# Maxima ahead of scores in PE's attention steps: a cross-attention and expert kernel on one core

**Trace summary.** One profiled execution on the slowest core, in us unless ns is written; L12 is line 12 of the kernel. 1 busy time (PEld: TensorE's weight loads), 2 busy tenths in 40 slices (PEclk: granted clock), 3 DMA queues, 4 the chain that ended last, 5 costly groups with the idle time before them and its releaser, 6 DMA issues.

```text
span 516.1 us, 10341 instructions
## 1 busy us (share of the span) xinstructions
PE 369.4 (72%) x2913; PEld 208.4 (40%) x2921; DVE 307.4 (60%) x422; ACT 224.3 (43%) x403; POOL 73.4 (14%) x264
## 2 busy tenths in 40 slices
PE   0744400254877788788878778789844999999996
PEld 0543300011222222222222222119833788888886
DVE  5304210399798898989898984000257747465653
ACT  1000140000678778877778788880011333232321
POOL 7000000001132322322232322110000000000000
PEclk9855555555699999999999999996565899999999
DMA  7994391100000010000000000200000011110201
GB/s 238 273 394 156 91 151 45 32 0 6 21 2 24 1 25 1 22 4 18 7 11 15 4 1 10 80 1 1 0 0 0 1 43 43 42 42 10 73 0 41
DMA packets 31088, 24.92 MB, mean 48 GB/s; under 512 B 7457, under 2 KB 28129, under 8 KB 30925
## 3 DMA queue, kind: packets, MB, share of 16 engines
q1 hardware_dynamic: 27837, 20.28, 13.4%
q10 hardware_dynamic: 2816, 3.42, 3.1%
q0 software_dynamic: 400, 0.77, 0.8%
HBM read 19.21 MB, written 5.11 MB: 47 GB/s over the span
## 4 chain that ended last, share of the span: by engine, by line
PE 55%; DVE 10%; SPq 8%; DMA 8%; issue 7%; ACT 6%; POOL 3%; POOLq 1%; DVEq 1%; ACTq 0%
PE PS L694 15%; PE PS L799 13%; PE PS L810 8%; PE PS L659 6%; PE PS L678 6%; DVE max_all L937 5%; ACT ctx_all L547 5%; SPq L248 5%; DMA k_scr<-k_parts 4%; PE PS L754 4%; DMA ctx_all<-in_ctxT 3%; POOL k_max L404 2%; SPq L268 2%; SPq L277 1%; PE PS L593 1%
## 5 line engine op out<-in xcount | busy, mean ns | idle before, releaser
L937 DVE TENSOR_REDUCE max_all<-PS 128x1024 f32 x160 | 188.3, 1220 | 51.6 <-PE PS L678 50.7
L547 ACT ACTIVATE ctx_all<-PS 128x512 f32<-128x512 f32 x320 | 169.0, 600 | 43.5 <-PE PS L659 43.1
L678 PE MATMUL PS<-k_max,q_st 52*128 52x256 bf16 x640 | 70.0, 299 | 74.8 <-POOL k_max L404 57.2
L659 PE MATMUL PS<-q_st,k_exp 52*128 52x512 bf16 x320 | 77.4, 386 | 14.0 <-ACT ctx_all L547 14.0
L678 PEld LDWEIGHTS PS<-k_max,q_st 52*128 52x128 bf16 x640 | 21.4, 97 | 162.3 <-DVE max_all L937 100.6
L694 PE MATMUL PS<-ctx_all,v_exp 128*9 128x512 f32 x640 | 84.5, 600 | 2.3 <-ACT ctx_all L547 2.2
L799 PE MATMUL PS<-xn_parts,w_parts 128*128 128x512 f32 (+1 forms) x288 | 71.6, 405 | 1.1 <-DVE w_parts L1009 1.1
L578 ACT ACTIVATE v_all<-PS 128x512 f32<-128x512 f32 (+1 forms) x48 | 28.5, 596 | 70.2 <-PE PS L799 70.2
L799 PEld LDWEIGHTS PS<-xn_parts,w_parts 128*128 128x128 f32 (+1 forms) x288 | 52.0, 184 | 15.6 <-issue 1.2
L1059 DVE TENSOR_TENSOR v_all<-v_all,PS 128x512 f32<-128x512 f32 (+1 forms) x48 | 32.5, 685 | 26.7 <-ACT v_all L578 26.6
L810 PEld LDWEIGHTS PS<-w_dn,v_all 128*128 128x128 f32 (+1 forms) x384 | 44.7, 191 | 1.3
(11 more groups left out here) (132 smaller groups left out, 200.7 us busy)
## 6 DMA issues: line engine op xcount, KB each, us to landing
k_buf<-in_mask SPq DMA_DIRECT2D x6, 1024.0 KB, 17.2
ctx_all<-in_ctxT SPq DMA_DIRECT2D x1, 3328.0 KB, 17.1
w_gu<-in_gu SPq DMA_DIRECT2D x8, 352.0 KB, 3.0
k_buf<-k_scr SPq DMA_DIRECT2D x80, 26.0 KB
q_scr<-o_sb ACTq DMA_DIRECT2D x6, 256.0 KB, 6.5
q_st<-q_scr ACTq DMA_DIRECT2D x2, 768.0 KB, 10.2
w_dn<-in_dn SPq DMA_DIRECT2D x8, 128.0 KB, 2.8
k_scr<-k_parts SPq DMA_DIRECT2D x5, 192.0 KB, 2.8
```

The lines of the kernel that those rows point to most:

```text
L547: nc.scalar.activation(prob[:, b, v, :], PS[:, RING[u], :], ACT.Exp).then_inc(exp_done, 1)
L659: last = nc.tensor.matmul(PS[:, RING[u], :], k_exp[rows_of(h), b, :], q_st[rows_of(h), s, c * 512:(c + 1) * 512], start=True, stop=not masked)
L678: last = nc.tensor.matmul(PS[:, bank + h, t * BLK:(t + 1) * BLK], q_st[rows_of(h), s, q0:q0 + P], k_max[rows_of(h), :], start=True, stop=n ...
L937: nc.vector.tensor_reduce(max_all[:, bass.ds(it, 1), :] .rearrange("p n (h t) -> p (n h) t", h=2)[:, :, 2 * g:2 * g + 2], PS[:, bank:bank ...
```

**Starting point.**

- median of 3 runs: 522.17 us (517.43 to 534.33)
- the profiled execution, its own time: 517.83 us
- its span: 516.1 us
- PE busy: 369.4 us (72%)
- VectorE (DVE) busy: 307.4 us (60%)
- ScalarE (ACT) busy: 224.3 us (43%)
- GpSimd (POOL) busy: 73.4 us (14%)
- steps with both parts: about 140 to 320 us of the span
- granted PE clock, 145 to 320 us: 1.00
- one reduction of VectorE (line 937), mean of 160: 1220 ns
- one exponential of ScalarE (line 547), mean of 320: 600 ns

**Reference program.**

```python
# cross attention, query = layernorm(x), key = value = ctx
q = einsum('bsd,hwd->bhsw', query, Wq) + bq[:, None, :]
k = einsum('btd,hwd->bhtw', key, Wk) + bk[:, None, :]
v = einsum('btd,hwd->bhtw', value, Wv) + bv[:, None, :]
logits = einsum('bhsw,bhtw->bhst', q, k)
logits = where(mask, -1e8, logits)
attn = einsum('bhst,bhtw->bhsw', softmax(logits), v) / sqrt(8)
x = x + einsum('bhsw,ohw->bso', attn, Wo) + bo
# experts, h = layernorm(x)
expert(h, g, u, d) = (silu(h @ g.T) * (h @ u.T)) @ d.T
x = x + expert(h, sg, su, sd) + sum_e w[e] * expert(h, rg[e], ru[e], rd[e])
```

**Change tried.** In each of a step's four groups `max_scores` is called before `scores` and the weighted values, not after them. No instruction is added or taken away, and the other engines' lists are the same.

```diff
@@ -703,6 +703,8 @@
                     m = pe.snap(mx[1] + nblk * mx[0])
                 for g in range(4):
                     b, c = divmod(g, 2)
+                    if mx is not None:
+                        max_scores(mx[0], m, g, masked)
                     if exp is not None:
                         scores(s, e, b, c, masked)
                         if g == 1 and not (first and s == 0):
@@ -714,8 +716,6 @@
                                 nc.tensor.matmul(PS[:, OB, :], zeros_b[:, 0:P], zeros_b[:, :], start=True, stop=True,
                                                  skip_group_check=True)
                             weighted_values(e, 0)
-                    if mx is not None:
-                        max_scores(mx[0], m, g, masked)
```

**After the run.** The kernel now needs 6.6% more time.

The changed kernel took 555.93 us (median of 4 runs, 551.57 to 562.05), the kernel before 521.35 us beside it (517.43 to 534.33): 34.6 us more. The ratio is 1.0662, with a 95% interval of 1.0523 to 1.0801.

What follows compares the result with a forecast made beforehand. No engine was taken as full; a chain of waits through PE, GpSimd and ScalarE bounds the step. At 1.05 us more in 33 steps, about +35 us, cut to +31 from the lower times before: 551 us, between 538 and 566.

Steps and rivals of the forecast that it cites:

- k_max comes no earlier: GpSimd's order is untouched, so group 0 of the maxima still starts 2.17 us after the weighted values began.
- the exponential comes onto the path: Second half of the scores needs a bank the first exponential (0.60 us) frees: maxima to weighted values 1.66 us, was 0.61.
- Two of its pieces: In the sum 0.2 + 0.41 + 0.60 + 0.25 + 0.2 = 1.66 us, the 0.25 and last 0.2 after the exponential, both estimates.
- The rest of the step: The later half of the step was to keep its order of waits.
- 1.05 us per step: Added cost of a step with both parts, which took 5.37 us before the change.
- 35 us for 33 steps: Both parts run in 33 of 40 steps: about +35 us, about +31 after slack and new head pairs.
- The start of the sum: About +31 us was to be counted from the lower end of the times before, giving 551 us.
- A lower granted clock: Risk on the upper side: PE, idle for longer, is granted a lower clock; no size given.
- The rival: VectorE closes 16.5 us idle behind PE, three ring banks absorb the scores' delay: about 510 us; faster by over 2%: 0.04.

**Why the prediction was right.**

The main cause of the measured 34.6 us is the one forecast: PE works its list in order, and the change put the next scores behind maxima whose operand, k_max, GpSimd copies only after the weighted values and its copy of v_exp. With nothing changed but GpSimd's order, so that k_max is copied first, the kernel with the new PE order took 516.79 us, 0.9923 of the kernel before (0.9894 to 0.9952), and the whole loss was gone.

- That k_max comes no earlier was right. The maxima's first group starts 2.17 us after the weighted values began, before and after. The Trainium skill (Perfetto Trace Analysis, Tensor Engine Instruction) says that GpSimd, like ScalarE and VectorE, takes its instructions strictly first in, first out. The traces agree: the k_max copy starts 0.37 us after the v_exp copy in the changed kernel (249.44 behind 249.07), although group 3 of the maxima, the other thing it waits for, stands ahead of these weighted values there, and it starts 0.97 us ahead of it (247.57 against 248.54) where the list has it first.
- That the exponential comes onto the path was right, and so was the sum. From the maxima to the second weighted values 1.66 us were forecast in place of 0.61 us; 1.69 us were measured, with 0.60 us of ScalarE in them. Two of its pieces were estimates that missed and cancelled: between the exponential's end and the second half of the scores 0.25 us were put and 0.05 us measured (251.22 to 251.27), between these scores and the weighted values 0.2 us were put and 0.39 us measured (251.27 to 251.66). The rest of the step was forecast to stay, and was 2.59 us in both.
- The forecast of 1.05 us per step holds for the step it was read from (5.37 to 6.45 us). As a mean over 30 steps at full clock it is 0.94 us (5.50 to 6.45 us; the latter is from the changed order with PE's wait for k_max filled by matmuls of zeros, which kept the clock up), since some steps of before were longer than 5.37 us. The forecast had taken 35 us for 33 steps down to about 31 us for slack and new head pairs, without a figure for either. That 33 steps at 0.94 us are 31 us, and that the kernel with the filled wait took 30.0 us more than the one before (549.53 against 519.53 us), is in that respect luck.
- The start of the sum was loose. The 31 us were to be added to the lower end of the times before, but 551 us less 31 us is 520 us, and the lowest time before was 517.43 us, from which the sum is 548 us.
- A lower granted clock was named as a risk and not put into the 551 us. It came. Measured beside each other, the changed kernel took 565.36 us and the one with PE's wait filled 549.53 us, so there the clock was worth 15.8 us; for the runs of the result 34.6 - 30.0 = 4.6 us of the median are left for it, an estimate by subtraction across two sets of runs. So the order costs about 30 us, and the clock a further 5 to 16 us that vary from one set of runs to the next. The forecast's upper bound of 566 us left room for that at the result's median of 555.93 us; single later runs came up to 569.5 us.
- The rival, that VectorE closes its idle time and the ring of three PSUM banks takes up the scores' delay, did not happen: VectorE's wait for the maxima rose from 16.5 to 60.9 us in the stretch with both parts. Nor did it show with k_max copied first: the early maxima do not hurt there (516.79 us), but the old order with the same copy edit took 517.17 us, so no gain of the new PE order is shown.
- The move of groups 1 to 3 hardly counts. With group 0 put back behind the first scores the kernel took 526.56 us, 6.4 us over the one before, for waits of PE for VectorE's reductions. With group 0 alone moved, a step was 6.56 us long in the mean, the full loss of the changed order. That kernel's runs took 574.59 to 612.71 us, more than the changed kernel's; in the fastest of them, the profiled one, PE was granted the lower clock (0.50) all through the steps without maxima.

**What to carry to other kernels.**

Before an instruction is moved forward in an in-order list, ask when its operand is ready, and what then stands behind it: the move costs what the waiting instruction now holds up, here about 1 us a step, though the operand came no later. Look for the order of the engine that makes the operand too, since the same GpSimd edit was worth 0.5% in one PE order and 39 us in the other (555.93 to 516.79 us, across two sets of runs with the kernel before within 1.2 us; about 33 us of them remain against the 549.53 us with the clock held up). And when PE idles more, look at the granted clock before putting all of a loss down to waits.

**What the runs showed of the hardware.**

The granted clock fell though no wait of PE for k_max was longer than 1.43 us. In the kernel before, at a clock of 1.00, PE was busy for 133.58 of 165.2 us (143.5 to 308.7) and waited for k_max for 0.8 us at most. In the changed kernel the wait for k_max was 0.94 to 1.43 us in a step at full clock, and the clock fell to 0.50 (1.2 of 2.4 GHz) at times, once for 20 us (200 to 220). Matmuls of zeros in that wait, which do no useful work, held it at 1.00 in these steps, though the first step of each head pair kept its wait of 0.94 to 1.06 us, and made the kernel 15.8 us faster. The Trainium skill (TensorE: Matmul & The Clock Gate, A second HAM failure mode: psum-queue depth-cycling) tells of a kernel in which PE "micro-idles between MM groups frequently enough that HAM oscillates" (HAM is its name for what sets the clock) between half and full clock. The trace agrees with that pattern: one idle piece of 0.94 to 1.43 us in each step, and stretches at 0.50 and at 1.00 side by side.

Which of the idle pieces bring the clock down is open. With group 0 alone moved, PE waited for k_max for 0.70 to 1.10 us in each step, and the clock stayed at 1.00 from 138 to 300 us, with PE busy for 123.00 of 162 us.

Later in the same kernel the clock was at 0.50 from 341 to 388 us although PE was busy for 42.96 of these 47 us. Why it stayed low there, where the changed kernel had 0.94 in its steps without maxima (350 to 380 us), was not found out.
